# Attention plus routed experts: earlier row loads, one weighted sum per unit, a second copy of xn in the shared stage

## The chip, the cores and the metric

The kernel runs on one core of a Trainium2 chip. The metric is device time in microseconds (us) of one execution, the median of several runs. The engines work side by side and wait for each other through semaphores: PE (TensorE, matmuls and transposes), DVE (VectorE), ACT (ScalarE), POOL (GpSimd) and SP (SyncE, which here only starts DMAs).

## The reference

```
xn = layernorm(x)                                  # x: 16 batches x 256 tokens x 256
q, k, v = xn@Wq+bq, xn@Wk+bk, xn@Wv+bv             # 16 heads of 16
s = softmax(q k^T / 4, over keys) v + xn           # per batch and head
e, score = top1(xn @ router^T); xr = xn * sigmoid(score)
routed = (up * silu(gate)) @ down_e                # gate, up from xr @ gate_up_e, 8 experts
shared = (silu(xn@Wsg) * (xn@Wsu)) @ Wsd
out = x + s * silu(shared + routed)
```

## The kernel before, in words

The program has four stages.

1. An opening (to about 100 us): layernorm of all 4096 rows into `xn_d` in DRAM, router, and a table of slots that sorts the tokens by expert.
2. Attention (about 100 to 404 us): 32 units of work, two for each batch, 8 heads in a unit. They run as steps w = 0 to 31, written out for each engine as its own list; the queues are in order, so what stands ahead in a list holds up what stands behind.
3. Routed experts (about 404 to 600 us): 39 slots of 128 rows.
4. Shared expert and the end (about 600 to 770 us): 16 pairs of 128-row tiles, one pair for each batch.

**A step of attention on PE (L1309 to L1347).** `max_t(w+1)` transposes the row maxima of the next unit (tile `mx`, written by DVE) and waits until DVE has done all eight reductions of that unit. Then eight pieces `both(w, c)`, c = 0 to 7. Each computes a part of the transposed scores of unit w (L1228, which ACT then turns into exponentials, `exps`, L716) beside a part of the scores of unit w+2 (L1204, whose maxima DVE reduces, L965). Score parts go through three PSUM banks in turn, the transposed ones through two, so `both(c)` also waits until ACT has done `exps(c-2)`. Between the pieces stand: `weighted(gr)` (L1252), the weighted sum of V for group gr of four heads; `v_tile` (L1189), which waits for DVE's `lo_parts` (L945); in odd steps `xt` (L1135), the transposes of the rows of a batch ahead, loaded from `xn_d` into `xst` (a part of the tile that the profile calls `late`); `out_t`, the transposes of the result `OTs`; and at the end `qk` (L1182), the projections for unit w+5.

**The same step on DVE.** `reduce_chunk` 0 of unit w+2, `lo_parts`, `max_lo`, chunks 1 to 3, `v_copy`, chunk 4, in odd steps `xt_rest` (L952), chunk 5, `norm` (reciprocal L976, products L984), chunks 6 and 7. The chunks of unit w+2 are all done in step w, and `max_t(w+2)` in step w+1 waits for them.

**SP.** In attention it starts the loads `rows` (L345), the copies `pack` (L359, six a unit) and `max_rows` (L367, two a unit) into the packed operands QP and KP. **POOL** meanwhile multiplies the loaded rows by their score and scatters them by expert (`scatter_loaded`, L551 to L557), and loads and splits expert weights.

**A pair of the shared stage.** PE needs the pair's rows of xn (`x2`) to transpose them (`pair_xt`). POOL gathers the routed rows `rb`, adds `sx` = sl + x2 (L627), and once ACT has `gz` multiplies (`o1`, L631) and adds x (`ob`, L634). SP loads sl and xl when `ob` of two pairs before is done, and the next x2 when PE and POOL have both read the old one.

Of the kernel before, what the change touches and what calls it, by code (L numbers as in the profile page):

```python
# [19 lines left out]
ACT = mybir.ActivationFunctionType  # L20
ALU = mybir.AluOpType
AX = mybir.AxisListType

P = 128
# [8 lines left out]
UH = 8  # L33
# [23 lines left out]
def build(nc, x, wq, wk, wv, bq, bk, bv, rw, wgu, wdn, wsg, wsu, wsd, out):  # L57
    ctx = ExitStack()
    with ctx:
        at = [16512]  # L60

        def sb(name, shape, dt=F32):
            n = 4
            for k in shape[1:]:
                n *= k
            t = nc.alloc_sbuf_tensor_at(name, shape, dt, offset=at[0])
            at[0] += (n + 31) // 32 * 32
            assert at[0] <= SBUF_END, (name, at[0])
            return t
# [117 lines left out]
        rb = sb("rb", [P, 2, 2, D])  # L187
        sl = sb("sl", [P, 2, 2, D])
        sx = sb("sx", [P, 2, 2, D])
        xl = sb("xl", [P, 2, 2, D])  # L190
        gz = sb("gz", [P, 2, 2, D])
        o1 = sb("o1", [P, 2, 2, D])
# [128 lines left out]
        def _(sp):  # L321
# [66 lines left out]
            def load_early(b):  # L388
                sp.dma_start(xa[:, :, :], xn_d[b * N:(b + 1) * N, :].rearrange("(t p) c -> p t c", p=P)).then_inc(xa_in, 16)
            load_early(0)  # L390
            pack(0, 3)

            def step(i, w):
                m, b = w % 2, i * (RING // 2) + w // 2
                if m == 1 and not (isinstance(i, int) and RING * i + w == 1):
                    sp.wait_ge(normed, count(i, w, 1, -1))
                    store_s(b - 1)
                if exists(i, w, 1):
                    max_rows(i, w + 1)
                if exists(i, w, AHEAD - 1):  # L400
                    pack(i, w + AHEAD - 1)
                if m == 0 and exists(i, w, 6):
                    sp.wait_ge(xt_ready, b + 2)
                    if not (isinstance(b, int) and b < 2):
                        sp.wait_ge(xr_ready, b * 4 + 8)
                    rows(b + 3, (w // 2 + 1) % 2, xst, xst_in)
                if isinstance(i, int) and i == 0 and w in (1, 3):
                    sp.wait_ge(xr_ready, 4 if w == 1 else 12)
                    load_early(w // 2 + 1)
# [50 lines left out]
            def pair(h, p, now, last, nxt, after):  # L460
                b, (h1, p1) = q_of(h, p), before_turn(h, p)
                if now:

                    wait(sp, o_done, b - 1)
                    sp.dma_start(sl[:, p, :, :], pair_rows(s_d, b)).then_inc(fin_in[p], 16)
                    sp.dma_start(xl[:, p, :, :], pair_rows(x, b)).then_inc(fin_in[p], 16)
                if after:

                    sp.wait_ge(x2_ready, b + 1)
                    sp.wait_ge(s_added, b + 1)  # L470
                    load_pair(b + 2, p)
                if last:
                    sp.wait_ge(o_done, b)
                    sp.dma_start(pair_rows(out, b - 1), ob[:, p1, :, :]).then_inc(o_out[p1], 16)
# [7 lines left out]
        def _(pool):  # L482
# [126 lines left out]
            def pair(h, p, now, last, nxt, after):  # L609
                b, (h1, p1) = q_of(h, p), before_turn(h, p)  # L610
                if now:

                    if first_pair(b):
                        for k in range(2):
                            pool.wait_ge(y_out[k], 16 * ((SLOTS + 1 - k) // 2))
                    wait(pool, z_added, b - 1)
                    g.tensor_copy(idx3[:, p, :], dest[:, bass.ds(b * 2, 2)]).then_inc(idx_set, 1)
                    pool.wait_ge(idx_set, b + 1)
                    pool.sem_inc(tiles_fetched, 1)
                    for j in range(2):  # L620
                        g.indirect_dma_start(out=rb[:, p, j, :], out_offset=None, in_=ys_d,
                                             in_offset=bass.IndirectOffsetOnAxis(ap=idx3[:, p, j:j + 1], axis=0))\
                         .then_inc(r_in[p], 16)
                if now:
                    pool.wait_ge(fin_in[p], h * 32 + 32)
                    pool.wait_ge(x2_in[p], h * 16 + 16)
                    g.tensor_tensor(sx[:, p, :, :], sl[:, p, :, :], x2[:, p, :, :], ALU.add).then_inc(s_added, 1)  # L627
                if last:
                    pool.wait_ge(z_silu, b)
                    pool.wait_ge(s_added, b)  # L630
                    g.tensor_tensor(o1[:, p1, :, :], gz[:, p1, :, :], sx[:, p1, :, :], ALU.mult).then_inc(gated, 1)  # L631
                    pool.wait_ge(gated, b)
                    wait(pool, o_out[p1], h1 * 16)
                    g.tensor_tensor(ob[:, p1, :, :], o1[:, p1, :, :], xl[:, p1, :, :], ALU.add).then_inc(o_done, 1)  # L634
# [5 lines left out]
        def _(act):  # L640
# [70 lines left out]
            def exps(i, w, c):  # L711
                gr, kt, hp = c // 4, c // 2 % 2, c % 2
                act.wait_ge(st_ready, count(i, w, 8, c + 1))
                if c % 4 == 0:
                    wait(act, pv_done, count(i, w, 2, gr - 1))
                a_.activation(PT[gr][:, kt, hp * 512:hp * 512 + 512], ps[:, ST + c % 2, :], ACT.Exp,  # L716
                              scale=DH ** -0.5).then_inc(exp_done, 1)

            def o_copy(i, w, gr):
                act.wait_ge(pv_done, count(i, w, 2, gr + 1))  # L720
                wait(act, ot_ready, count(i, w, 1, -1))
                a_.activation(OTs[:, w % 2, gr, :], ps[:, PV, gr * N:(gr + 1) * N], ACT.Copy).then_inc(o_copied, 1)

            def step(i, w):
                first = isinstance(i, int) and RING * i + w == 0
                if not first and exists(i, w, AHEAD - 1):
                    hi_parts(i, w + AHEAD - 1)
                if exists(i, w, 1):
                    max_hi(i, w + 1)
                exps(i, w, 0)  # L730
                exps(i, w, 1)
                exps(i, w, 2)
                if not first:
                    o_copy(i, w - 1, 1)
                exps(i, w, 3)
                if w % 2 == 1 and exists(i, w, AHEAD):
                    xt_copy(i * (RING // 2) + (w // 2 + 3), (w // 2 + 1) % 2)
                exps(i, w, 4)
                exps(i, w, 5)
                o_copy(i, w, 0)  # L740
                exps(i, w, 6)
                exps(i, w, 7)

# [1 line left out]
                for w in range(RING):  # L745
                    step(i, w)
            pairs(act, body)
            o_copy(TURNS, -1, 1)

            def xf_round(h, p):  # L750
                q = q_of(h, p)
# [377 lines left out]
        def _(pe):  # L1129
# [112 lines left out]
                    here(0)  # L1242
                    here(1).then_inc(st_ready, 1)

            def weighted(i, w, gr):

                pe.wait_ge(exp_done, count(i, w, 8, 4 * gr + 4))
                wait(pe, o_copied, count(i, w, 2, gr))
                for kt in range(2):
                    for h in range(4):  # L1250
                        head = UH * (w % 2) + 4 * gr + h
                        ins = mmul(ps[32 * h:32 * h + 32, PV, gr * N:(gr + 1) * N], V[:, (w // 2) % 2, kt, head, :],  # L1252
                                   PT[gr][:, kt, h * N:(h + 1) * N], start=(kt == 0), stop=(kt == 1),
                                   tile_position=(0, 32 * h))
                ins.then_inc(pv_done, 1)

            def out_t(i, w):
                pe.wait_ge(o_copied, count(i, w, 2, 2))
                for gr in range(2):
                    for j in range(2):  # L1260
                        c = (2 * gr + j) * P
                        ins = transpose(ps[:, TRN, c:c + P], OTs[:, w % 2, gr, j * P:(j + 1) * P])
                ins.then_inc(ot_ready, 1)
# [43 lines left out]
            def step(i, w):  # L1307
# [4 lines left out]
                if exists(i, w, 1):  # L1312
                    if not first:
                        wait(pe, normed, count(i, w, 1, -1))
                    max_t(i, w + 1)
                both(i, w, 0)
                both(i, w, 1)
                if not first:
                    weighted(i, w - 1, 1)
                both(i, w, 2)  # L1320
                both(i, w, 3)
                if exists(i, w, 2):

                    if exists(i, w, AHEAD - 1):
# [4 lines left out]
                if xt_here:  # L1329

                    pe.wait_ge(m_lo, count(i, w, 1, 2))
                    xt(None, 1 - par, i * (RING // 4) + ((w // 2 + 3) // 2 + 1))
                both(i, w, 4)
                both(i, w, 5)
                weighted(i, w, 0)
                if not first:
                    if exists(i, w, 1):
                        pe.wait_ge(m_lo, count(i, w, 1, 2))
# [24 lines left out]
                ins.then_inc(xf_ready, 1)  # L1363


            weighted(TURNS, -1, 1)
            xf(0, 0)
            pe.wait_ge(normed, UNITS - 1)
            out_t(TURNS, -1)
# [162 lines left out]
```

## Time and profile before

| | us |
|---|---|
| median of 3 runs (765.20 to 769.73) | 767.42 |
| the profiled execution | 771.38 |
| its span, first to last instruction | 769.8 |
| PE busy, matmuls | 681.1 (88%) |
| DVE busy | 433.6 (56%) |
| ACT busy | 329.4 (43%) |
| POOL busy | 297.7 (39%) |

The mean granted clock of TensorE is 0.915. The busy shares are means over the four stages. In the rows below, a timeline row gives the start and the length in us, the engine, the line, what is written and read, and in brackets the idle time ahead of it and what ended it. A row with a count (x4) merges instructions; its length runs to the end of the last.

### The profile page before, as it was taken

The page shows a single profiled execution, that of the slowest core. Times are in us where ns is not written, and L with a number is a line of the kernel's source. Part 1 is how long each engine was busy: PE and PEld are TensorE (multiplying, and loading weights), DVE is VectorE, ACT ScalarE, POOL GpSimd, SP SyncE. Part 2 cuts the span into 40 slices and gives each one's busy share as a digit, 9 for nine tenths or more (in the row PEclk, how much of TensorE's full clock was granted, in tenths as well). Part 3 has the DMA queues.
Part 4 walks back from the last instruction along what each step waited for, and adds up shares of the span by engine and source line. Part 5 has one row for each costly group of instructions (what it writes and reads, how often), then busy time and mean ns, then how long its engine had stood idle before and what let it go on. Part 6 is the DMA issues. An engine that isn't in the chain of part 4 may idle for free.

```text
span 769.8 us, 17261 instructions
## 1 busy us (share of the span) xinstructions
PE 681.1 (88%) x5438; PEld 551.4 (72%) x5439; DVE 433.6 (56%) x933; ACT 329.4 (43%) x693; POOL 297.7 (39%) x330
## 2 busy tenths in 40 slices
PE   0777799998989898999899999999999888888994
PEld 0456566665666566666558888888888888888994
DVE  6856868786868685887413444444444434434442
ACT  1342266665656574776542333333322233333332
POOL 8000145443433333320000537468100466666656
PEclk9775599998989997999659999999999999999997
DMA  8463256756665766665005444242111334334442
GB/s 266 166 173 60 59 164 167 195 140 138 149 151 128 170 134 163 126 140 99 17 28 165 136 136 136 81 142 103 55 55 35 117 124 124 116 124 127 133 127 83
DMA packets 85884, 95.25 MB, mean 124 GB/s; under 512 B 9456, under 2 KB 79984, under 8 KB 85840
## 3 DMA queue, kind: packets, MB, share of 16 engines
q1 hardware_dynamic: 78848, 72.78, 35.7%
q0 software_dynamic: 6992, 21.90, 9.6%
q8 instruction: 26, 0.43, 0.3%
q14 instruction: 18, 0.15, 0.1%
HBM read 46.15 MB, written 22.81 MB: 90 GB/s over the span
## 4 chain that ended last, share of the span: by engine, by line
PE 58%; DMA 11%; DVE 8%; issue 7%; SPq 7%; POOL 5%; ACT 2%; POOLq 0%; DVEq 0%; ACTq 0%
PE ps L1387 22%; PE ps L1135 9%; PE ps L1228 8%; DMA late<-xn_d 7%; SPq L359 6%; PE ps L1252 5%; PE ps L1182 4%; PE ps L1414 4%; PE ps L1189 2%; PE ps L1478 2%; DVE mx L965 2%; POOL o L631 2%; POOL sx L627 1%; DMA x<-xn_d 1%; DMA xl<-in_x 1%
## 5 line engine op out<-in xcount | busy, mean ns | idle before, releaser
L965 DVE TENSOR_REDUCE mx<-ps 128x2 f32<-128x512 f32 x256 | 164.6, 678 | 59.6 <-PE ps L1204 59.6
L1228 PE MATMUL ps<-QP,KP 50*128 50x256 f32 x512 | 108.7, 334 | 4.2 <-DVE mx L965 2.9
L1204 PE MATMUL ps<-KP,QP 48*128 48x256 f32 x512 | 109.0, 336 | 1.5 <-DVE mx L965 1.3
L1228 PEld LDWEIGHTS ps<-QP,KP 50*128 50x128 f32 x512 | 78.3, 207 | 39.9 <-issue 17.4
L1387 PE MATMUL ps<-WHI,xTf 128*128 x312 | 101.2, 406 | 0.6 <-ACT xTf L754 0.6
L1414 PE MATMUL ps<-xT,SHI 128*128 128x256 f32 x512 | 87.7, 283 | 0.9 <-ACT xT L775 0.8
L716 ACT ACTIVATE PT<-ps 128x512 f32<-128x512 f32 x128 | 69.7, 596 | 33.6 <-PE ps L1228 33.0
L716 ACT ACTIVATE late<-ps 128x512 f32<-128x512 f32 x128 | 72.3, 588 | 20.7 <-PE ps L1228 20.7
L1204 PEld LDWEIGHTS ps<-KP,QP 48*128 48x128 f32 x512 | 78.7, 208 | 3.2 <-DVE mx L965 2.3
L551 POOL COPY idx<-dest 128x1 int32<-128x1 int32 (+1 forms) x32 | 5.8, 180 | 189.5 <-DMA late<-xn_d 114.6
L1414 PEld LDWEIGHTS ps<-xT,SHI 128*128 128x128 f32 x512 | 73.0, 192 | 1.3 <-issue 1.0
L1073 DVE TENSOR_TENSOR hTs<-ps,hTs 128x512 fp32r<-128x512 f32 x39 | 27.0, 692 | 80.0 <-ACT hTs L766 80.0
L762 ACT ACTIVATE sgb<-ps 128x512 f32<-128x512 f32 x39 | 23.3, 598 | 92.7 <-PE ps L1387 92.7
L541 POOL TENSOR_TENSOR WLO<-WRAW,WHI (+1 forms) x32 | 58.8, 1839 | 6.1 <-POOL WHI L538 5.9
L1387 PEld LDWEIGHTS ps<-WHI,xTf 128*128 128x128 f32 x312 | 53.5, 190 | 8.7 <-issue 1.2
L1103 DVE TENSOR_TENSOR hb<-sgb,ps 128x512 f32<-128x512 f32 x32 | 22.0, 687 | 58.5 <-PE ps L1414 57.3
L1387 PE MATMUL ps<-WHI,hTs 128*128 x312 | 53.1, 293 | 0.0
L1182 PE MATMUL ps<-xT,W3HI 128*128 128x256 f32 x256 | 49.7, 322 | 3.2 <-DVE xT L952 3.2
L531 POOL DMA_DIRECT2D WRAW<-in_wgu x16 | 9.1, 567 | 110.6 <-PE ps L1387 104.7
L1414 PE MATMUL ps<-xT,SLO 128*128 128x256 f32 x256 | 51.6, 283 | 0.0
L1387 PE MATMUL ps<-WLO,xTf 128*128 x156 | 48.9, 394 | 0.0
L1182 PEld LDWEIGHTS ps<-xT,W3HI 128*128 128x128 f32 x256 | 40.0, 217 | 8.0 <-issue 2.8
(164 smaller groups left out, 1366.4 us busy)
## 6 DMA issues: line engine op xcount, KB each, us to landing
QP<-stag SPq DMA_DIRECT2D x96, 128.0 KB, 3.4
KP<-stag SPq DMA_DIRECT2D x96, 128.0 KB, 4.2
WRAW<-in_wgu POOLq DMA_DIRECT2D x16, 512.0 KB, 5.3
xin<-xs_d SPq DMA_DIRECT2D x39, 128.0 KB, 2.1
ys_d<-yb SPq DMA_DIRECT2D x39, 128.0 KB, 1.7
x_all<-in_x SPq DMA_DIRECT2D x4, 1024.0 KB, 9.3
xn_d<-xnr SPq DMA_DIRECT2D x8, 512.0 KB, 2.9
late<-xn_d SPq DMA_DIRECT2D x16, 256.0 KB, 4.1
```

The source lines that it names most:

```text
L359: sp.dma_start(place(t, s, 0, MROW)[n:MROW:3, :].bitcast(F32).rearrange("d (h t) -> d h t", t=N), stag[:, w % 2, a, l, :].bitcast(F32)).th ...
L541: g.tensor_tensor(lo, raw, hi.bitcast(F32), ALU.subtract).then_inc(done, 1)
L716: a_.activation(PT[gr][:, kt, hp * 512:hp * 512 + 512], ps[:, ST + c % 2, :], ACT.Exp, scale=DH ** -0.5).then_inc(exp_done, 1)
L965: v.reduce_max(mx[:, w % 2, 2 * hp:2 * hp + 2, j], SA[c % 3], AX.X).then_inc(s_reduced, 1)
L1073: v.tensor_tensor(hTs[:, p1, 1, :], ps[:, 4, :], hTs[:, p1, 0, :].bitcast(F32), ALU.subtract)\
L1135: return nc.tensor.transpose(dst, src, ident[:, :])
L1182: ins = mmul(ps[:, PROJ, a * N:(a + 1) * N], W3[wp][:, a, k, w % 2 * P:(w % 2 + 1) * P], xT[:, par, xp, k, :], start=(n == 0 and k == 0), ...
L1204: return mmul(SA[c % 3][:, h, :], q[:, col + j * P:col + (j + 1) * P], k[:, col:col + N], start=True, stop=True, tile_position=(HALF * (s ...
L1228: return mmul(ps[:, ST + c % 2, h * N:(h + 1) * N], k[:, col + kt * P:col + (kt + 1) * P], q[:, col:col + N], start=True, stop=True, tile_ ...
L1252: ins = mmul(ps[32 * h:32 * h + 32, PV, gr * N:(gr + 1) * N], V[:, (w // 2) % 2, kt, head, :], PT[gr][:, kt, h * N:(h + 1) * N], start=(kt ...
L1387: ins = mmul(ps[:, bank, 0:width], stationary[:, xp, k * P:(k + 1) * P], moving(wp, k), start=(n == 0 and k == 0), stop=(n == 2 and k == c ...
L1414: ins = mmul(ps[:, 2 * half + up, c * N:(c + 1) * N], (SHI, SLO)[wp][:, k, col:col + P], xT2[:, p, xp, k, :], start=(n == 0 and k == 0), s ...
```

## The change

In attention, the load of the rows of batch b+4 stands at the head of SP's even step 2b, ahead of `max_rows` and `pack`; before, batch b+3 was loaded behind them in that step. It waits for the scatter of batch b+2 where it waited for that of b+1. The two groups of `weighted` of one unit become one piece of PE's list, which stands in the next step behind `max_t`; ACT copies the result once with 512 columns where it copied twice 256. In the shared stage a second copy of the pair's xn, `nl`, is loaded for POOL's addition, and the next load of x2 waits for PE alone.

```diff
+        nl = sb("nl", [P, 2, 2, D])
...
             load_early(0)
+            sp.wait_ge(xt_ready, 2)
+            rows(3, 1, xst, xst_in)
             pack(0, 3)
...
+                if m == 0 and exists(i, w, 8):
+                    sp.wait_ge(xt_ready, b + 3)
+                    if not (isinstance(b, int) and b < 1):
+                        sp.wait_ge(xr_ready, b * 4 + 12)
+                    rows(b + 4, w // 2 % 2, xst, xst_in)
                 if exists(i, w, 1):
                     max_rows(i, w + 1)
                 if exists(i, w, AHEAD - 1):
                     pack(i, w + AHEAD - 1)
-                if m == 0 and exists(i, w, 6):
-                    sp.wait_ge(xt_ready, b + 2)
-                    if not (isinstance(b, int) and b < 2):
-                        sp.wait_ge(xr_ready, b * 4 + 8)
-                    rows(b + 3, (w // 2 + 1) % 2, xst, xst_in)
...
                     sp.dma_start(sl[:, p, :, :], pair_rows(s_d, b)).then_inc(fin_in[p], 16)
+                    sp.dma_start(nl[:, p, :, :], pair_rows(xn_d, b)).then_inc(fin_in[p], 16)
                     sp.dma_start(xl[:, p, :, :], pair_rows(x, b)).then_inc(fin_in[p], 16)
                 if after:
                     sp.wait_ge(x2_ready, b + 1)
-                    sp.wait_ge(s_added, b + 1)
                     load_pair(b + 2, p)
...
-                    pool.wait_ge(fin_in[p], h * 32 + 32)
-                    pool.wait_ge(x2_in[p], h * 16 + 16)
-                    g.tensor_tensor(sx[:, p, :, :], sl[:, p, :, :], x2[:, p, :, :], ALU.add).then_inc(s_added, 1)
+                    pool.wait_ge(fin_in[p], h * 48 + 48)
+                    g.tensor_tensor(sx[:, p, :, :], sl[:, p, :, :], nl[:, p, :, :], ALU.add).then_inc(s_added, 1)
...
-            def weighted(i, w, gr):
-                pe.wait_ge(exp_done, count(i, w, 8, 4 * gr + 4))
-                wait(pe, o_copied, count(i, w, 2, gr))
-                for kt in range(2):
+            def weighted(i, w):
+                wait(pe, o_copied, count(i, w, 1, 0))
+                for gr in range(2):
+                    pe.wait_ge(exp_done, count(i, w, 8, 4 * gr + 4))
+                    for kt in range(2):
...
                     max_t(i, w + 1)
+                if not first:
+                    weighted(i, w - 1)
                 both(i, w, 0)
                 both(i, w, 1)
-                if not first:
-                    weighted(i, w - 1, 1)
                 both(i, w, 2)
-                both(i, w, 3)
...
+                both(i, w, 3)
                 both(i, w, 4)
                 both(i, w, 5)
-                weighted(i, w, 0)
...
```

On PE, around the start of an odd step of the loop, the order before is this (QP, KP rows are the score pieces, PT and late with V the weighted sum, W3HI the projections of V):

```order
L1135 MATMUL ps<-ident,mx 16x128
L54 REGISTER_ALU x2
L1228 MATMUL ps<-QP_100,KP_104 128x256
L1204 MATMUL ps<-KP_104,QP_100 128x256
...
L1252 MATMUL ps<-PT_125,V 32x256 x8
...
L1189 MATMUL ps<-W3HI,xT 128x256 x2
...
L1252 MATMUL ps<-late,V 32x256 x8
L1342 ISA
L1135 MATMUL ps<-ident,OTs 128x128 x4
```

Now it is this:

```order
L1136 MATMUL ps<-ident,mx 16x128
L1254 MATMUL ps<-late,V 32x256 x8
L1250 REGISTER_ALU
L1254 MATMUL ps<-PT_125,V 32x256 x8
L54 REGISTER_ALU x2
L1229 MATMUL ps<-QP_100,KP_104 128x256
L1205 MATMUL ps<-KP_104,QP_100 128x256
...
L1190 MATMUL ps<-W3HI,xT 128x256 x2
...
L1136 MATMUL ps<-ident,OTs 128x128 x4
```

Both groups of the weighted sum stand between the transpose of the maxima and the first score piece; none stands between the score pieces. DVE's list is the same in both kernels.

On SP, at an even step of the loop, before:

```order
L367 DMA QP_100<-mm 1x16x128 x2
L353 ISA
L359 DMA QP_101<-stag 16x8x256 x3
L359 DMA KP_105<-stag 16x8x256 x3
L403 ISA
L405 ISA
L345 ISA
L345 DMA late<-xn_d 128x2x256
L412 ISA
L412 DMA s_d<-sst 128x2x256
```

and now:

```order
L404 ISA
L346 ISA
L346 DMA late<-xn_d 128x2x256
L365 ISA
L368 DMA QP_100<-mm 1x16x128 x2
L354 ISA
L360 DMA QP_101<-stag 16x8x256 x3
L360 DMA KP_105<-stag 16x8x256 x3
L415 ISA
L415 DMA s_d<-sst 128x2x256
```

The row load moved from behind the packing copies to ahead of the maxima's copies, and it is that of the batch after.

## Rows read from the trace of the kernel before

**Rows 1.** Waits between 106 and 398 us: total us, times, longest.
```profile
PE ps L1135 <- DMA late<-xn_d: 15.1, 10, 3.0
```
**Rows 2.** Timeline of PE, attention: transposes of maxima, and one of rows.
```profile
100.55 0.27 PE L1135 MATMUL ps<-ident,mx 128*16 128x128 f32 x1
...
213.21 0.27 PE L1135 MATMUL ps<-ident,mx 128*16 128x128 f32 x1
219.56 1.09 PE L1135 MATMUL ps<-ident,late 128*128 128x128 f32 x4 [2.70 <-DMA late<-xn_d]
227.34 0.27 PE L1135 MATMUL ps<-ident,mx 128*16 128x128 f32 x1
...
274.20 0.27 PE L1135 MATMUL ps<-ident,mx 128*16 128x128 f32 x1
283.24 0.28 PE L1135 MATMUL ps<-ident,mx 128*16 128x128 f32 x1
291.38 0.27 PE L1135 MATMUL ps<-ident,mx 128*16 128x128 f32 x1
...
349.92 0.27 PE L1135 MATMUL ps<-ident,mx 128*16 128x128 f32 x1
```
**Rows 3.** Timeline of PE inside the step that starts at 283.24.
```profile
284.12 1.07 PE L1252 MATMUL ps<-PT,V 128*32 128x256 f32 x16
285.13 0.38 PE L1228 MATMUL ps<-QP,KP 50*128 50x256 f32 x1
...
285.90 0.50 PE L1189 MATMUL ps<-W3HI,xT 128*128 128x256 f32 x2
...
286.80 0.38 PE L1228 MATMUL ps<-QP,KP 50*128 50x256 f32 x1
```
**Rows 4.** Timeline of DVE in the same step.
```profile
284.02 0.69 DVE L965 TENSOR_REDUCE mx<-ps 128x2 f32<-128x512 f32 x1 [0.83 <-PE ps L1204]
...
285.41 0.27 DVE L969 SCALAR_TENSOR_TENSOR mm<-ps,mm 16x128 fp32r<-16x128 f32 x1
...
289.28 0.26 DVE L976 RECIPROCAL rden<-ps 128x16 f32<-128x16 f32 x1 [0.28 <-PE ps L1135]
...
289.98 1.28 DVE L965 TENSOR_REDUCE mx<-ps 128x2 f32<-128x512 f32 x2
```
**Rows 5.** Timeline of ACT in the same step.
```profile
284.29 1.05 ACT L716 ACTIVATE late<-ps 128x512 f32<-128x512 f32 x2
...
286.16 0.38 ACT L722 ACTIVATE OTs<-ps 128x256 f32<-128x256 f32 x1
```
**Rows 6.** Stretches: length, busy us of PE, PEld, DVE, ACT, POOL, clock, DMA share, GB/s.
```profile
356.00:358.00 2.00, 0.53 (x8) 0.33 (x7) 1.84 (x5) 1.08 (x2) 0.00 (x0) 1.00 0.77 192
358.00:360.00 2.00, 1.98 (x21) 1.25 (x25) 1.20 (x3) 1.35 (x3) 0.00 (x0) 0.75 1.08 138
```
**Rows 7.** Timeline of PE, shared stage: transposes of x2.
```profile
650.55 0.65 PE L1135 MATMUL ps<-ident,x 128*128 128x128 f32 x4 [1.99 <-DMA x<-xn_d]
659.68 0.60 PE L1135 MATMUL ps<-ident,x 128*128 128x128 f32 x4
...
732.07 0.65 PE L1135 MATMUL ps<-ident,x 128*128 128x128 f32 x4 [2.16 <-DMA x<-xn_d]
```
**Rows 8.** Timeline of POOL, shared stage.
```profile
639.91 1.29 POOL L634 TENSOR_TENSOR ob<-o,xl 128x512 f32<-128x512 f32 x1
...
646.12 1.46 POOL L627 TENSOR_TENSOR sx<-sl,x 128x512 f32<-128x512 f32 x1 [1.71 <-DMA xl<-in_x]
...
649.29 1.26 POOL L634 TENSOR_TENSOR ob<-o,xl 128x512 f32<-128x512 f32 x1 [0.17 <-POOL o L631]
...
655.00 1.30 POOL L627 TENSOR_TENSOR sx<-sl,x 128x512 f32<-128x512 f32 x1 [0.92 <-DMA xl<-in_x]
```
**Rows 9.** Timeline of SP's queue, shared stage.
```profile
642.19 0.38 SPq L465 DMA_DIRECT2D sl<-s_d  x1
642.66 0.42 SPq L466 DMA_DIRECT2D xl<-in_x  x1
```
**Rows 10.** Stretches of the shared stage, columns as in rows 6.
```profile
642.00:644.00 2.00, 2.00 (x19) 2.00 (x18) 0.00 (x0) 0.60 (x1) 1.55 (x2) 1.00 0.63 182
644.00:646.00 2.00, 2.00 (x20) 2.00 (x18) 0.95 (x2) 0.63 (x1) 0.42 (x1) 1.00 1.00 336
```

More of the change, by code:

```diff
@@ L713, in exps, with o_copy @@
                 act.wait_ge(st_ready, count(i, w, 8, c + 1))
-                if c % 4 == 0:
-                    wait(act, pv_done, count(i, w, 2, gr - 1))
+                if c == 0:
+                    wait(act, pv_done, count(i, w, 1, 0))
                 a_.activation(PT[gr][:, kt, hp * 512:hp * 512 + 512], ps[:, ST + c % 2, :], ACT.Exp,
                               scale=DH ** -0.5).then_inc(exp_done, 1)
-            def o_copy(i, w, gr):
-                act.wait_ge(pv_done, count(i, w, 2, gr + 1))
+            def o_copy(i, w):
+                act.wait_ge(pv_done, count(i, w, 1, 1))
                 wait(act, ot_ready, count(i, w, 1, -1))
-                a_.activation(OTs[:, w % 2, gr, :], ps[:, PV, gr * N:(gr + 1) * N], ACT.Copy).then_inc(o_copied, 1)
+                a_.activation(OTs[:, w % 2, :, :].rearrange("p g q -> p (g q)"), ps[:, PV, :], ACT.Copy).then_inc(o_copied, 1)
             def step(i, w):
@@ L729, in step @@
                     max_hi(i, w + 1)
+                if not first:
+                    o_copy(i, w - 1)
                 exps(i, w, 0)
@@ L732, in step @@
                 exps(i, w, 2)
-                if not first:
-                    o_copy(i, w - 1, 1)
                 exps(i, w, 3)
@@ L739, in step @@
                 exps(i, w, 5)
-                o_copy(i, w, 0)
                 exps(i, w, 6)
@@ L747, in _ @@
             pairs(act, body)
-            o_copy(TURNS, -1, 1)
+            o_copy(TURNS, -1)
             def xf_round(h, p):
@@ L1243, in both @@
                     here(1).then_inc(st_ready, 1)
-            def weighted(i, w, gr):
-                pe.wait_ge(exp_done, count(i, w, 8, 4 * gr + 4))
-                wait(pe, o_copied, count(i, w, 2, gr))
-                for kt in range(2):
[L1250 to L1254, printed above, removed]
+            def weighted(i, w):
[3 more added lines that the diff above has]
+                    for kt in range(2):
+                        for h in range(4):
+                            head = UH * (w % 2) + 4 * gr + h
+                            ins = mmul(ps[32 * h:32 * h + 32, PV, gr * N:(gr + 1) * N], V[:, (w // 2) % 2, kt, head, :],
+                                       PT[gr][:, kt, h * N:(h + 1) * N], start=(kt == 0), stop=(kt == 1),
+                                       tile_position=(0, 32 * h))
                 ins.then_inc(pv_done, 1)
             def out_t(i, w):
-                pe.wait_ge(o_copied, count(i, w, 2, 2))
+                pe.wait_ge(o_copied, count(i, w, 1, 1))
                 for gr in range(2):
@@ L1315, in step @@
                     max_t(i, w + 1)
+                if not first:
+                    weighted(i, w - 1)
                 both(i, w, 0)
                 both(i, w, 1)
-                if not first:
-                    weighted(i, w - 1, 1)
                 both(i, w, 2)
-                both(i, w, 3)
                 if exists(i, w, 2):
@@ L1363, in xf @@
                 ins.then_inc(xf_ready, 1)
-            weighted(TURNS, -1, 1)
+            weighted(TURNS, -1)
             xf(0, 0)
```

## The prediction

> **What bounds the kernel now.** I read the page first, then the waits of attention, then PE's timeline there, and DVE's and ACT's beside it. The waits show ten stalls of PE for rows of xn, 15.1 us in all [rows 1]; this is what the earlier load aims at. The timeline turns it into steps. A step is the time from one transpose of the maxima to the next. From 100.55 to 349.92 there are 26 steps, 13 pairs of an odd and an even one, 249.4 us or 19.18 a pair [rows 2]. Where no load is late, the odd step takes 283.24 - 274.20 = 9.04 and the even one 291.38 - 283.24 = 8.14, 17.18 a pair [rows 2]. So late rows and what hangs on them cost 249.4 - 13 x 17.18 = 26.1 us. That is more than the waits themselves: the step at 213.21 lost 2.70 to the load and took 14.13, 2.4 more than 9.04 + 2.70 [rows 2], at a clock that had fallen. That is the most the earlier load can give.
>
> What bounds the step when nothing is late? The reader is to see a closed chain in DVE's rows. The step's transpose of maxima starts at 283.24, DVE's first reduction at 284.02, after 0.83 idle; DVE then works with one gap of 0.28 until 289.98 + 1.28 = 291.26, and the next transpose follows at 291.38 [rows 2, 4]. It must wait for DVE's last reduction, and DVE's first must wait for the first score piece behind the transpose. In numbers: 0.78 from transpose to DVE's start, 7.24 on DVE, 0.12 back: 8.14, the whole step. PE is nearly full too, but it has this one loop that nothing can shorten except fewer things on it.
>
> In the shared stage PE waits for x2: 1.99 at 650.55, none at 659.68 [rows 7]. From 650.55 to 732.07 there are 8 pairs, 10.19 a pair, where the one without a wait takes 9.13.
>
> **The earlier load.** It removes the stalls of rows 1 and their tail: 26 us at most, if nothing takes their place. Its price is one DMA issue ahead of `max_rows` on SP, instead of behind `pack`; the maxima's copies are needed only in the next step, and DVE finishes the values that they wait for at 285.41, over 5 us before that step begins [rows 2, 4]. The new wait is on POOL's scatter of a batch whose rows are also asked for a pair earlier. Behind it on SP stand `max_rows` and `pack`, for which PE waits. In steady running the scatter is a step or more ahead; in the opening, where POOL also scatters the early batches, I see room for one delay of 0 to 3 us, and count 0, as the longer steps below cover it.
>
> **The weighted sum.** No instruction is added. One group takes 285.13 - 284.12 = 1.01 us of PE [rows 3]. Before, the two stood behind pieces that DVE and ACT were still digesting: while PE did the first, DVE had chunks 0 and 1 and the work between them. Now both stand between the transpose and the first score piece, so 2 x 1.01 = 2.0 us are put into the loop, and DVE's list has nothing that it could do first: `reduce_chunk(0)` is at its head. The idle 0.83 ahead of it [rows 4] should become 2.85.
>
> The even step, from its transpose as 0. DVE starts at 0.78 + 2.0 = 2.8. Its work of 7.24 loses the gap of 0.28, since the result's transposes no longer come late. Does another piece come late? ACT copies the 512 columns (some 0.5; half of them took 0.38 [rows 5]) ahead of its first exponential, which so ends near 3.5; piece 2 starts then, and DVE wants it at 5.0. `v_tile` waits for `lo_parts`, done when the row after it starts: 285.41 - 284.02 = 1.39 behind DVE's start [rows 4], here 4.2. It takes 286.80 - 285.90 = 0.9 [rows 3], so piece 3 starts at 5.1 and is there at 5.5, when DVE wants it at 5.6. No wait. The step is 2.8 + 6.96 + 0.12 = 9.9 us against 8.14.
> The odd step has the rows' transposes between `v_tile` and piece 3, some 0.6 more, so DVE waits about 0.5 there; it keeps its other small gaps. Bounds are 9.04 + 1.7 and 9.04 + 2.5; I take 11.1.
>
> A pair is then 21.0 us. Thirteen pairs: 13 x (21.0 - 19.18) = +23.7 against the profiled run, late rows already gone from it. The step at 349.92 gets 1.7 longer as well; those behind it have less on DVE and give about 1 back. At both ends of the stage one group moves (one fewer in the first step, one more behind the last): 0. Attention: **+24**. The bound below is a step lengthened by nothing, -26; above, each step by 2.5, which is 26 x 2.5 - 26 = +39, without the clock.
>
> **The clock.** With 2.0 us of each step idle on PE the granted clock is at stake. After the stretch 356 to 358, in which PE was busy 0.53 of 2.00, it was 0.75 in the next, so it had dropped to the lower of its two levels (1.2 GHz) for a part of it [rows 6]; that step had idled 1.5 us in one piece. In the new step I count gaps on PE of 0.7 (piece 2 behind ACT), 0.4 (`v_tile`), 0.4 (piece 5) and 0.7 at the end, and in the odd step one near 1.3 ahead of the result's transposes. They are shorter than 1.5. I count one fall at the 2.4 us of rows 2. The Trainium skill ("TensorE: Matmul & The Clock Gate", A second HAM failure mode: psum-queue depth-cycling) tells of a kernel whose short idles between groups of matmuls made the clock swing, and this speaks for more falls; rival B prices it.
>
> **The shared stage.** PE's wait goes, down to 9.13 a pair. What is late next is POOL's own loop: `ob` ends at 639.91 + 1.29 = 641.20, sl and xl are asked for, `sx` starts at 646.12, and the next `ob` ends at 650.55: 9.35; the next `sx` starts 4.45 after that instead of 4.92 [rows 8]. The mean loop without a wait for ACT is 4.68 + 4.43 = 9.1. `nl` lies inside it, ahead of xl. At least it adds an issue, 642.66 - 642.19 = 0.47 [rows 9]. The DMA engines are full there: 1.00 at 336 GB/s [rows 10], so 256 KB cost 0.78; and if the x2 load, which now follows at once, mixes in, 1.56. I take 0.78: 9.9 a pair against 10.19, 15 pairs, **-4**; ends: 9.6, -9; 10.7, +7.
> The Trainium skill ("Trainium Kernel Development and Optimization", Key Constraints) says that DMAs of all queues run on the same 16 DMA engines and interleave, and rows 10 agree with the full share; by it the transfer and not the issue is the price, the 0.78.
>
> **Sum.** 771.4 of the profiled execution + 24 - 4 + 2.4 = 793.8. It stood 4 us above the median of the runs, which are what is compared: **790**.
>
> **The rivals.**
> A, the forecast: weighted sums in the loop, clock mostly up. 780 to 802.
> B, the clock falls once in every pair: 12 more falls of 2.4, +29: 819 (803 to 835). For it: four gaps in each step, and a fall after a gap of 1.5. Against it: many steps before had over 1 us of wait for rows and no tail.
> C, the other side: the two weighted sums cost the loop nothing, since PE or ACT and not DVE's reductions set the step, and the late rows go: 767.4 - 26 - 4 = 737 (725 to 755). For it: PE is full in the clean step. Against it: the chain of rows 4 closes to 0.00. It decides at 26.1/26 = 1.0 us: if a step is lengthened by less, attention gets no slower.
> D, halfway: a step grows by about 1 us, because the wider run of pieces gives PE back switching time and DVE finds less to wait for. 755 to 778, centre 766.
> E, the change doesn't do what it says: SP, waiting for POOL's scatter, holds back `max_rows`, and PE waits for these instead of for rows. That adds to A some 3 us a pair, 830.
>
> **How the numbers follow.** A 0.55, B 0.14, C 0.13, D 0.14, E 0.04. About 0.5% (763.6 to 771.3) is what a measurement here can tell from no change. Faster takes C and a third of D: 0.17. Same is a part of D: 0.08. Slower is the rest: 0.75. The range 762 to 822 leaves out C with the low end of D (0.15) and the top of B with E (0.06). A's own range is 780 to 802.
>
> **What would show it.** In attention PE's waits for `late` are gone; DVE's idle ahead of its first reduction of a step grows from 0.83 to near 2.8; steps are near 9.9 and 11.1; PE's busy share there falls to about 0.8. `sx` starts some 5.3 us behind the `ob` before it, and PE's wait for x2 is gone. The prediction is wrong if DVE's idle stays under 2, or steps alternate near 8.2 and 9.0 (C); if the clock row shows 0.5 in stretches of most pairs it is B; if `max_rows` are issued late on SP, E.

## The result and the profile after

| | before | after |
|---|---|---|
| median, us | 767.73 (4 runs) | 825.30 (4 runs, 824.23 to 830.62) |
| span of the profiled execution, us | 769.8 | 822.4 |
| PE busy | 681.1 (88%) | 696.0 (85%) |
| DVE busy | 433.6 (56%) | 437.1 (53%) |
| mean granted clock | 0.915 | 0.905 |

The ratio is 1.077, with a 95% interval of 1.071 to 1.082. The forecast was 790 in a range of 762 to 822: slower was right, the size was not.

The 52.6 us of span fall into the stages like this. Steps 1 to 26 are the 26 steps that the prediction counts.

| stretch | before | after | difference |
|---|---|---|---|
| start to step 1 | 100.55 | 95.84 | -4.7 |
| steps 1 to 26 | 249.4 | 299.0 | +49.7 |
| step 27 to the first expert matmul | 52.9 | 58.9 | +6.0 |
| routed experts | 197.4 | 196.9 | -0.5 |
| shared stage, from POOL's first copy of gather indices on | 169.6 | 171.7 | +2.1 |

The page of the changed kernel has these two rows. The first is the group of DVE's reductions, with busy time and mean on one side, idle time ahead of them on the other; the second gives the clock in 40 slices, in tenths.

```profile
L966 DVE TENSOR_REDUCE mx<-ps 128x2 f32<-128x512 f32 x256 | 167.2, 681 | 121.2 <-PE ps L1205 120.9
...
PEclk9986688999889888989765999999999999999997
```

The reductions take as long as before, but DVE idles 121.2 us ahead of them, where it was 59.6. PE no longer waits for rows in attention. PE's timeline, cut to the transposes of the maxima, shows two kinds of steps:

```profile
154.44 0.27 PE L1136 MATMUL ps<-ident,mx 128*16 128x128 f32 x1
...
164.33 0.27 PE L1136 MATMUL ps<-ident,mx 128*16 128x128 f32 x1 [0.25 <-DVE mx L966]
...
175.50 0.27 PE L1136 MATMUL ps<-ident,mx 128*16 128x128 f32 x1
...
187.48 0.41 PE L1136 MATMUL ps<-ident,mx 128*16 128x128 f32 x1
```

The even step at 154.44 takes 9.89 and the odd one 11.17, against 8.14 and 9.04 in [rows 2]. The next even step takes 11.98. Of the 13 even steps 3 are near 9.8 and 10 take 11.7 to 12.0; the odd steps behind a long one take 11.65 to 12.0. The stretches inside that long step say why (columns as in [rows 6]):

```profile
178.00:179.00 1.00, 0.30 (x7) 0.11 (x4) 0.86 (x2) 1.00 (x3) 0.00 (x0) 1.00 0.00 0
...
181.00:182.00 1.00, 0.47 (x8) 0.28 (x5) 0.86 (x2) 0.89 (x2) 0.00 (x0) 0.81 0.04 8
182.00:183.00 1.00, 1.00 (x6) 0.78 (x7) 1.00 (x3) 0.54 (x2) 0.00 (x0) 0.50 0.04 8
...
188.00:189.00 1.00, 1.00 (x16) 0.47 (x16) 0.00 (x0) 0.70 (x3) 0.69 (x2) 0.77 0.89 321
```

PE is busy 0.30 of one microsecond and 0.47 of another, then the clock goes to its lower level (1.2 GHz) from near 181.5 until 188.5. That costs 2.1 us in this step and 0.5 in the next, and 26 us in all, as the 26 steps would take 273 at 9.85 and 11.15. It happens once in each of ten of the 13 pairs. The step at 154.44 has the same kinds of gaps (PE busy 0.46, 0.67 and 0.55 of three of its microseconds) and kept the clock; no run shows what decides between the two.

The chain that the prediction drew shows in DVE's timeline, and PE's gaps beside it, in the clean step:

```profile
157.07 0.69 DVE L966 TENSOR_REDUCE mx<-ps 128x2 f32<-128x512 f32 x1 [2.78 <-PE ps L1205]
...
160.08 0.69 DVE L966 TENSOR_REDUCE mx<-ps 128x2 f32<-128x512 f32 x1 [0.16 <-PE ps L1205]
...
157.77 0.38 PE L1229 MATMUL ps<-QP,KP 50*128 50x256 f32 x1 [0.54 <-ACT late L718]
...
158.60 0.50 PE L1190 MATMUL ps<-W3HI,xT 128*128 128x256 f32 x2 [0.33 <-DVE stag L946]
...
160.70 0.38 PE L1229 MATMUL ps<-QP,KP 50*128 50x256 f32 x1 [0.45 <-ACT late L718]
```

DVE's idle ahead of its first reduction went from 0.83 [rows 4] to 2.78. PE has the three gaps that the prediction named, at piece 2 for ACT, at `v_tile` for DVE and at piece 5 for ACT.

In the shared stage one `ob` ends at 689.28. SP's loads behind it and the next `sx`, which answers [rows 8], are:

```profile
690.73 0.42 SPq L469 DMA_DIRECT2D nl<-xn_d  x1
691.24 0.42 SPq L470 DMA_DIRECT2D xl<-in_x  x1
691.92 0.37 SPq L433 DMA_DIRECT2D x<-xn_d  x1
...
695.20 1.26 POOL L629 TENSOR_TENSOR sx<-sl,nl 128x512 f32<-128x512 f32 x1 [2.71 <-DMA xl<-in_x]
696.18 0.65 PE L1136 MATMUL ps<-ident,x 128*128 128x128 f32 x4 [1.47 <-DMA x<-xn_d]
```

`sx` starts 5.9 us behind the `ob` before it here and 6.3 on average, where it was 4.6 on average. PE still waits for x2: it is now asked for early, but stands behind three other loads in one burst.

### The profile page after: what moved, and what is told of

It reads as the page before. It is cut to its first block, busy times and chain, and to the rows that moved or that the text cites. A ratio compares the mean times of both kernels' runs of the same rounds, so it can differ in the third digit from the quotient of the medians.

```text
span 822.4 us, 17104 instructions
## 1 busy us (share of the span) xinstructions
PE 696.0 (85%) x5438; PEld 564.5 (69%) x5439; DVE 437.1 (53%) x933; ACT 328.9 (40%) x661; POOL 296.7 (36%) x330
## 4 chain that ended last, share of the span: by engine, by line
PE 60%; issue 14%; DVE 13%; POOL 8%; ACT 2%; DMA 1%; POOLq 0%; DVEq 0%; ACTq 0%
PE ps L1388 20%; PE ps L1136 9%; PE ps L1254 9%; PE ps L1229 8%; PE ps L1183 7%; DVE mx L966 5%; PE ps L1190 4%; DVE stag L946 3%; POOL rb L624 3%; POOL o L633 2%; POOL sx L629 2%; PE ps L1415 1%; ACT late L718 1%; DVE xT L953 1%; PE ps L1152 1%
## 5 line engine op out<-in xcount | busy, mean ns | idle before, releaser
L966 DVE TENSOR_REDUCE mx<-ps 128x2 f32<-128x512 f32 x256 | 167.2, 681 | 121.2 <-PE ps L1205 120.9
L1229 PE MATMUL ps<-QP,KP 50*128 50x256 f32 x512 | 117.1, 345 | 33.4 <-DVE mx L966 17.1
L1229 PEld LDWEIGHTS ps<-QP,KP 50*128 50x128 f32 x512 | 81.4, 214 | 73.8 <-DVE mx L966 29.6
L1205 PE MATMUL ps<-KP,QP 48*128 48x256 f32 x512 | 116.2, 344 | 3.4 <-DVE mx L966 3.2
L718 ACT ACTIVATE PT<-ps 128x512 f32<-128x512 f32 x128 | 71.5, 598 | 41.0 <-PE ps L1229 40.4
L1205 PEld LDWEIGHTS ps<-KP,QP 48*128 48x128 f32 x512 | 80.7, 212 | 5.1 <-DVE mx L966 4.1
L1183 PE MATMUL ps<-xT,W3HI 128*128 128x256 f32 x256 | 54.9, 348 | 3.2 <-DVE xT L953 3.2
L1183 PEld LDWEIGHTS ps<-xT,W3HI 128*128 128x128 f32 x256 | 44.5, 241 | 8.4 <-issue 4.2
L679 ACT ACTIVATE stag<-ps,bqk 128x256 fp32r<-128x256 f32 x64 | 26.8, 470 | 48.4 <-PE ps L1183 48.4
```

The costliest lines, as they stand in the source:

```text
L966: v.reduce_max(mx[:, w % 2, 2 * hp:2 * hp + 2, j], SA[c % 3], AX.X).then_inc(s_reduced, 1)
L1183: ins = mmul(ps[:, PROJ, a * N:(a + 1) * N], W3[wp][:, a, k, w % 2 * P:(w % 2 + 1) * P], xT[:, par, xp, k, :], start=(n == 0 and k == 0), ...
L1205: return mmul(SA[c % 3][:, h, :], q[:, col + j * P:col + (j + 1) * P], k[:, col:col + N], start=True, stop=True, tile_position=(HALF * (s ...
L1229: return mmul(ps[:, ST + c % 2, h * N:(h + 1) * N], k[:, col + kt * P:col + (kt + 1) * P], q[:, col:col + N], start=True, stop=True, tile_ ...
```

## The experiments

All were timed in three rounds beside the kernel before, whose median in these runs lay between 767.6 and 770.0. "Steps" is steps 1 to 26, "clean" the even and the odd step without a fall of the clock or a late load, "pair" the mean time from one end of `ob` to the next in the shared stage (without the last one, of some 2.6). Steps and pairs are read from one profiled execution of each kernel.

| run | median | ratio, 95% interval | steps | clean | pair |
|---|---|---|---|---|---|
| before | 767.7 | 1 | 249.4 | 8.1, 9.0 | 10.08 |
| after | 825.3 | 1.071 to 1.082 | 299.0 | 9.8, 11.15 | 10.54 |
| rows alone | 750.8 | 0.973 to 0.990 | 228.5 | 8.1, 8.75 | 10.19 |
| weighted sum alone | 827.2 | 1.066 to 1.088 | 301.9 | 9.8, 11.15 | |
| shared stage alone | 773.6 | none | | | 10.65 |
| after, lo_parts first | 805.7 | 1.043 to 1.061 | 278.8 | 9.5, 10.8 | |
| after, gaps filled | 811.3 | 1.049 to 1.064 | 280.4 | 9.97, 11.17 | |
| after, block ahead of maxima | 825.1 | 1.062 to 1.079 | 310.3 | none | |
| after, three moves | 800.5 | 1.035 to 1.049 | 286.0 | 9.1, 10.8 | |
| after, block behind piece 1 | 840.2 | 1.093 to 1.115 | 309.4 | 10.6, 11.5 | |
| rows, opening mended | 740.1 | 0.956 to 0.969 | 220.1 | 8.1, 8.75 | |
| added load, x2 as before | 784.8 | 1.010 to 1.032 | | | 11.37 |
| early sl and nl | 753.6 | 0.974 to 0.996 | | | 9.16 |
| rows mended, early sl and nl | 721.9 | 0.933 to 0.952 | 219.8 | 8.1, 8.75 | 9.16 |

**Which part costs: the rows alone.** The two SP edits of the diff, on the kernel before.

> The kernel before with the earlier row load alone; the weighted sums stay between the score pieces and the shared stage is as before. Theory 1 (the weighted sum ahead of the first score piece lengthens the loop, the rows alone are a gain): no wait for late rows, steps of 9.04 and 8.14 us throughout, clock up in attention, 13 pairs x 2.0 us less: 767 - 26 = 742. Rival (SP, waiting for POOL's scatter, issues the maxima's copies late, and this is what made the changed kernel slow): steps above 10, time at or above 767.

750.8. The even steps take 8.1 to 8.3 and the odd ones 8.65 to 8.8, but for one of 9.63 and the step at 115.28, which took 16.91. The rows are a gain, and the rival falls, except in the opening. The timelines of SP, POOL and PE show that one step:

```profile
107.37 0.59 SPq L389 DMA_DIRECT2D xa<-xn_d  x1
117.30 0.37 SPq L345 DMA_DIRECT2D late<-xn_d  x1
117.77 1.18 SPq L367 DMA_DIRECT2D QP<-mm  x2
...
116.61 0.60 POOL L554 TENSOR_TENSOR xr<-late,score 128x256 f32<-128x256 f32 x1
...
120.74 0.58 PE L1230 MATMUL ps<-QP,KP 50*128 50x256 f32 x1 [5.19 <-DMA QP<-mm]
```

SP stands ahead of the row load until POOL has finished the products of its fourth scatter at 117.2, and the maxima's copies are queued behind it. PE waits 5.19 us for them, and behind this wait the clock fell as well (0.50 from 121 to 127).

**The weighted sum alone.**

> The kernel before with the one weighted sum per unit alone; rows are asked for as late as before, the shared stage is as before. Theory 1: the steps are as in the changed kernel, near 9.9 and 11.1 where the clock holds and near 11.8 where it has fallen, since with longer steps the late rows come in time or nearly: 767 + 50 = 817 (812 to 830). Rival (SP's new order is to blame): 767 or a little more.

827.2, and its clean steps are those of the changed kernel to 0.02 us. The whole loss of attention is this part. Next to it the earlier load brings almost nothing: with steps that are 2 us longer, only one wait of PE for rows is left, of 0.9 us, in a first step of 14.13 where the changed kernel has 11.36. Steps 27 and 28 are as in the changed kernel too (10.7 and 12.1; the rows alone leave them at 8.1 and 9.5).

**The shared stage alone.**

> The kernel before with the second copy of xn in the shared stage alone. Theory 1 (the fourth load lies in POOL's loop, in which the DMA engines are full): a pair goes from 10.1 to 10.5 us, but the first pairs start sooner: 769 (765 to 774), and PE still waits for x2. Rival (the loop has slack, as x2 no longer waits for POOL): 9.1 a pair, 752.

773.6, without an interval; a pair takes 10.65. The total alone would not carry it, as the runs span 764 to 779; the pair does: it is 10.4 to 10.65 in all seven kernels with this change and 10.1 to 10.2 in the four that keep the old shared stage.

**The loop: lo_parts ahead of DVE's first reduction.**

```diff
-                ahead(0)
                 if not first and exists(i, w, AHEAD - 1):
                     lo_parts(i, w + AHEAD - 1)
                 if exists(i, w, 1):
                     max_lo(i, w + 1)
+                ahead(0)
```

> The changed kernel, with lo_parts and max_lo moved ahead of DVE's first reduction of a step, so that DVE does them (0.78 + 0.20 us) while PE does the weighted sum. Theory 1 (the loop over DVE sets the step): a step where the clock holds goes from 9.86 and 11.15 to 8.9 and 10.2, and PE idles less, so that the clock falls less often: 825 - 26 - 10 to 25 = 775 to 789. Rival (PE, or the order of pieces on it, sets the step and DVE has slack): 825, no change.

805.7: faster than the changed kernel, but the clean steps only went to 9.49 and 10.8, by 0.35 where the loop over DVE alone promised 0.98. DVE's timeline of a clean step:

```profile
214.44 0.88 DVE L946 SCALAR_TENSOR_TENSOR stag<-ps,bqk,stag 128x256 fp32r<-128x256 f32 x2 [1.09 <-ACT stag L679]
...
216.05 2.03 DVE L966 TENSOR_REDUCE mx<-ps 128x2 f32<-128x512 f32 x3 [0.55 <-PE ps L1205]
218.74 0.69 DVE L966 TENSOR_REDUCE mx<-ps 128x2 f32<-128x512 f32 x1 [0.66 <-PE ps L1205]
```

`lo_parts` itself now waits 1.09 for ACT, and DVE's first reduction starts as far behind the transpose as before (2.6 us). Then DVE waits 0.66 for piece 3. That piece stands behind `v_tile`, this behind piece 2, this waits for ACT's first exponential, and this stands behind ACT's copy of the weighted sum. ACT and PE in the same step:

```profile
215.62 0.60 ACT L724 ACTIVATE OTs<-ps 128x512 f32<-128x512 f32 x1 [1.07 <-PE ps L1254]
216.11 1.08 ACT L718 ACTIVATE late<-ps 128x512 f32<-128x512 f32 x2
...
216.83 0.38 PE L1229 MATMUL ps<-QP,KP 50*128 50x256 f32 x1 [0.61 <-DVE mx L966]
```

The profile puts PE's 0.61 down to DVE's reduction, which ended last, at 216.74. In the kernel, piece 2 has no wait for a reduction of this step; it waits for the first exponential, which ended just before. So a second chain, through ACT and PE, was nearly as long as the first.

**The clock: gaps filled.** Spare matmuls of 128x256 whose results are overwritten, four or two at a time in the places shown and more at the end of a step, into banks free at that point:

```diff
+                if fill:
+                    pe.wait_ge(s_reduced, count(i, w + 2, SC, -2))
+                    spare(2, 4)
                 both(i, w, 2)
+                if fill:
+                    pe.wait_ge(s_reduced, count(i, w + 2, SC, 1))
+                    spare(0, 2)
...
```

> The changed kernel with spare matmuls (results overwritten, 128x256 each) in PE's gaps of a step: 4 ahead of piece 2, 2 ahead of v_tile, 2 ahead of piece 5, in odd steps 8 ahead of the result's transposes, in even ones 4 at the end. They only keep PE busy. Theory 1 (half of the slowdown is the lower clock, which the gaps bring about): the clock holds, all steps take some 10.0 and 11.3 us instead of 11.8 and 11.8 in 10 of 13 pairs, the clock row shows 1.00 in attention: 825 - 22 = 803 (798 to 812). Rival (the clock falls for another reason, or the added work costs what it saves): 825 or more.

811.3, with more work on PE. From the third pair on steps are 9.95 to 9.98 and 11.15 to 11.22, with one exception (13.95 and 11.41), and the clock is up in attention, as the page's row shows:

```profile
PEclk9996599999999999999867999999999999999997
```

Within the 26 steps the clock fell once instead of ten times, behind a stretch of 2.64 us in which PE stood idle (the exception). So the clock was lost to PE's gaps, and a clean step is what the prediction had worked out. Steps 1 to 26 fell by 18.7 us. Of the rest of the 26, the exception took 4.2, the odd steps of the first two pairs 1.2, and clean even steps that are 0.1 longer most of what is left.

**The second chain: the block ahead of the maxima, and three moves together.** The first swaps `weighted` and `max_t` on PE. The second adds the order of the run with lo_parts first and puts ACT's copy behind its second exponential.

> The changed kernel with the weighted sum ahead of the transpose of the maxima, no longer between it and the first score piece. Theory 1 (DVE's loop through the weighted sum is the only bound): the loop is 2.0 shorter, and the next one, from DVE's chunk 4 over piece 7, qk, the weighted sum and piece 0, gives clean steps near 9.2 and 9.9; 825 - 20 = 805. Rival, from the run with lo_parts first (a second chain on PE with ACT in it, as long as DVE's loop: weighted sum, ACT's copy of 512 columns ahead of its first exponential, piece 2, v_tile, piece 3): clean steps near 9.6 and 10.9, 815 to 825.

> The changed kernel with three moves together: the weighted sum ahead of the transpose of the maxima, lo_parts and max_lo ahead of DVE's first reduction, and ACT's copy behind its second exponential. It breaks both chains. If there are these two chains and no third: clean steps 8.2 to 8.8 (even) and 9.0 to 9.6 (odd), clock mostly up, 825 - 55 = 770 (755 to 785), the shared stage as in the changed kernel. If the merged weighted sum is bad by itself (one block of 2.0 us in which neither ACT nor DVE gets a new score piece): steps stay above 9.2, above 795.

825.1: no gain. Odd steps took 14.2 to 14.3 and even ones 9.6 to 9.7, in every pair. The clock fell in each of the 13 pairs, so there is no clean odd step to read; the even one agrees with the rival. With three moves 800.5, and in clean steps 9.1 to 9.3 and 10.8, above the 8.2 to 8.8 and 9.0 to 9.6 that two broken chains would give. The last experiment asked why.

**Place or block: the one sum behind pieces 0 and 1.**

> The changed kernel with the one weighted sum behind pieces 0 and 1 instead of ahead of them, where the first of the two groups stood before the change. It parts the place of the block from its being one block. If the place alone costs (DVE starved ahead of its first reduction): DVE's idle there goes back to 0.8 and the clean steps to 8.2 to 8.4 and 9.0 to 9.2, total 825 - 60 = 765. If one block is bad wherever it stands (ACT may not start the exponentials of the next unit before the block has read the old ones, so piece 2 waits for block, copy and exponential): DVE's first idle is 0.8, but PE waits above 1 us ahead of piece 2, clean steps near 9.6 and 10.4, total 805 to 825.

840.2, the slowest of all. DVE is fed first, and still a clean even step takes 10.6. ACT's and PE's timelines in a clean odd step, which starts at 216.42 and takes 11.52:

```profile
219.29 0.60 ACT L724 ACTIVATE OTs<-ps 128x512 f32<-128x512 f32 x1 [1.94 <-PE ps L1254]
219.79 1.08 ACT L718 ACTIVATE late<-ps 128x512 f32<-128x512 f32 x2
...
220.51 0.38 PE L1229 MATMUL ps<-QP,KP 50*128 50x256 f32 x1 [1.28 <-ACT late L718]
...
223.55 0.38 PE L1229 MATMUL ps<-QP,KP 50*128 50x256 f32 x1 [0.52 <-DVE mx L966]
```

PE waits 1.28 us ahead of piece 2: ACT waits 1.94 for the block, copies, then makes the first new exponential, which may not overwrite the old ones before the block has read them. The clean steps are even longer than the 9.6 and 10.4 expected. One block cost in all three places tried, and its place decided who waits. Two things came together with it in the change and in every one of these runs: one semaphore frees both halves of the exponentials (before, the first exponential waited for the first group alone), and one copy takes both. No run parts these from the block itself.

**The opening.** On the kernel with the rows alone; the wait asks for the scatter that frees the buffer:

```diff
-                        sp.wait_ge(xr_ready, b * 4 + 12)
+                        sp.wait_ge(xr_ready, b * 8 if isinstance(b, int) and b < 3 else b * 4 + 12)
```

> The kernel before with the earlier row load, whose wait in the opening (batches 1 and 2) asks only for the scatter that frees its buffer: 8 and 16 instead of 16 and 20 on the semaphore. In the run with the rows alone one early step took 16.9 us instead of 8.75, SP standing ahead of the maxima's copies until POOL had done four scatters. Theory (that wait is the cause): that step is 8.8, 751 - 8 = 743 (738 to 748). Rival (something else in the opening, such as DMA traffic, holds it): 751.

740.1, and the step that took 16.91 takes 8.68. The longest of the 26 is now 8.91.

**The shared stage: what the added load costs by itself.**

> The kernel before with the second copy of xn loaded and used in the shared stage, but the next load of x2 still waits for POOL's addition, as before. It parts the price of the added load from that of the x2 load that now follows it at once. If the x2 load mixing into the burst is the larger part: a pair takes 10.2 to 10.3 us in the shared stage, against 10.1 before and 10.6 with the whole change. If the added load alone is: 10.5 or more. Total 765 to 775.

784.8 and 11.37 a pair, above both expectations. The added load lengthens the chain that ends at PE, since x2 is still asked for behind `sx`; PE waited 3.53 us for one of them. It costs 1.3 us a pair, and dropping the wait of x2, the other half of the change, gives 0.7 back. On average `sx` starts 6.1 us behind the `ob` before it, against 4.6 before; with x2 asked for at once it is 6.3 to 6.5. So x2 in the burst costs a little, and the wait for `sx` was the dearer of the two.

**The shared stage: early sl and nl.** POOL adds `nl` and x2 waits for PE alone, as in the change. On SP, in pair b:

```diff
                     wait(sp, o_done, b - 1)
-                    sp.dma_start(sl[:, p, :, :], pair_rows(s_d, b)).then_inc(fin_in[p], 16)
-                    sp.dma_start(xl[:, p, :, :], pair_rows(x, b)).then_inc(fin_in[p], 16)
+                    sp.dma_start(xl[:, p, :, :], pair_rows(x, b)).then_inc(xl_in[p], 16)
...
+                if nxt:
+                    wait(sp, s_added, b)
+                    addends(b + 1, 1 - p)      # sl and nl of the next pair
```

> The kernel before with another form of the shared change: sl and nl of a pair are asked for as soon as POOL has added the pair before, on a semaphore of their own, and only xl waits for the end of the pair whose buffer it takes. The loop over SP's loads and POOL loses its transfer. Theory (that transfer, in a burst in which the DMA engines are full, is what keeps POOL and then PE at 10.1 to 10.6 a pair): PE's bound of 9.13 a pair is reached, 768 - 15 = 753 (749 to 758). Rival (POOL's own work of some 7.5 us a pair with its waits for ACT is the bound): 765.

753.6. `sx` follows the gathers at once, and PE's transposes of x2 have no wait:

```profile
658.78 1.30 POOL L635 TENSOR_TENSOR sx<-sl,nl 128x512 f32<-128x512 f32 x1
...
660.50 0.60 PE L1144 MATMUL ps<-ident,x 128*128 128x128 f32 x4
669.57 0.60 PE L1144 MATMUL ps<-ident,x 128*128 128x128 f32 x4
```

A pair takes 9.16, and PE's transposes follow each other every 9.07: PE itself is the bound.

**Both gains.**

> The kernel before with the earlier row load, its opening waits mended, and the early sl and nl of the run beside this one; the weighted sums stay as before. The gains add if the stages are apart: 768 - 25 - 15 = 728 (722 to 735).

721.9, a ratio of 0.943 (0.933 to 0.952): faster than both kernels, and by about the sum of the two.

## Why the prediction missed

**The step, right.** The weighted sums between the transpose and the first piece: 9.9 and 11.1 were forecast, 9.8 to 9.9 and 11.15 came, and DVE's idle ahead of its first reduction went to 2.78 where 2.85 was forecast. DVE waited 0.60 for piece 3 of the odd step, where 0.5 was forecast. The +23.7 for 13 pairs stands: clean pairs of 21.0 would give 273.

**The clock, the step that failed.** "I count one fall at the 2.4 us" was the term. The price was nearly right (2.6 a fall), the count was not: ten falls, 26 us. The gaps were named and nearly all well sized (0.54, 0.33 and 0.45 where 0.7, 0.4 and 0.4 were written, 1.1 to 1.2 in the odd step where 1.3 was, but 0.25 at the end of the step and not 0.7). But each was compared with the one idle piece of 1.5 us in [rows 6] by itself. The falls came with several gaps near each other, none above 1.21; with the gaps filled there was one fall instead of ten. Rival B, at 14%, was what happened, with 819 against 825. The reason given against it, "many steps before had over 1 us of wait for rows and no tail", does not hold in the trace of before:

```profile
141.27 0.63 PE L1135 MATMUL ps<-ident,late 128*128 128x128 f32 x4 [1.25 <-DMA late<-xn_d]
259.55 0.72 PE L1135 MATMUL ps<-ident,late 128*128 128x128 f32 x4 [2.65 <-DMA late<-xn_d]
```

Six waits for rows were above 1 us. Two of them, 1.20 and 1.25, had no fall behind them; the four of 2.65 to 3.04 each had one. And a step with one wait says little of steps with four gaps. The Trainium skill ("TensorE: Matmul & The Clock Gate", A second HAM failure mode: psum-queue depth-cycling) tells of a kernel whose clock swings because PE idles briefly and often between groups of matmuls. The trace agrees, with ten falls in 26 steps, and I gave it too small a chance.

**The shared stage, wrong sign.** -4 forecast, +2.1 measured. `sx` starts 1.7 us later on average (6.3 behind `ob` against 4.6) and not 0.78, and a pair is 10.5 where 9.9 was forecast. From `sx` to the end of `ob` it takes 4.0 or 4.5 us, close to the 4.43 of the forecast; the 4.5 are the pairs, about half, in which `ob` took 1.8 us instead of 1.3. That it is inside the upper bound of 10.7 shows that the burst was priced too cheaply, not overlooked.

**The ends.** Step 27 and what follows got 6.0 longer where I had +0.7. Steps 27 and 28 took 2.6 more each, and they did so with the weighted sum alone too, but not with the rows alone, so this is the weighted sum's; how it splits into chain and clock stays open. The opening got 4.7 shorter. At least a part of this is scatter: the stretch took 98.5 to 100.6 in the profiles of the three other kernels that leave it as it was, and 97.8 to 102.0 in the others that keep the one weighted sum. I had said that the moved group cancels at the two ends (0); together they are +1.3.

**"This one loop that nothing can shorten except fewer things on it".** The sentence gave the right number and was not the whole cause. Taking 0.98 off the loop shortened a clean step by 0.35, and with the block moved out of it, steps stayed above 9. The sum in one block delays the exponentials as well.

**The earlier load.** I called 26.1 us the most it could give; with the opening mended it gave 29.3. The odd step fell from 9.04 to 8.75: the one that I had taken as undisturbed still had a bit of late rows in it. The stretch of 26 steps itself took 245.2 to 252.8 in the other profiles of kernels that leave attention as it was, so the last digits of 26.1 and 29.3 say little. The delay in the opening, "0 to 3 us", is 8.2 us in the kernel with the rows alone, with the clock that fell behind it; in the changed kernel PE has no such wait, covered as was said.

The terms add up: 52.6 of span is 23.7 of longer steps, 26 of clock, 6.0 in the end of attention, 2.1 in the shared stage, less 4.7 in the opening and 0.5 in the routed experts. The forecast had 22.4.

## What to carry to other kernels

Work that is moved to where other engines wait for what stands behind it can cost nearly its whole length, even when no instruction is added: here 1.7 to 2.1 us a step for 2.0 us of matmuls. Lay out the step for every engine, and expect a second chain just behind the first. When PE was busy nearly all of the time before and is not after, add its gaps up over a stretch instead of judging them one by one, and price the lower clock as the likely case. When parts of a change touch different stages, time them one by one: here one gained 17 us (29 with its wait in the opening mended), and another that lost 59 hid it.

## What the hardware showed that I had not expected

Ten of 13 pairs lost the clock with no gap over 1.21 us, while before it a single wait of 1.25 us in an otherwise full step had gone by without a fall (the step at 136.45 took 10.50, which is 9.04 and the wait and little else). And the load of `nl` alone, 256 KB more in a burst that already had the DMA engines full, put off the start of `sx` by 1.5 us on average (6.1 against 4.6), where 256 KB by the rate of [rows 10] are 0.78.
